# Fetching three tiles in two rounds by single-row transfers, and a layer norm in two steps, in a two-layer GIN kernel

**Trace summary.** How to read it: one execution, slowest core, us unless ns; L and a number is a source line. 1 busy time by engine, 2 the same in 40 slices (tenths; PEclk the granted TensorE clock), 3 DMA queues, 4 the chain that set the end, 5 groups by cost and what they waited for, 6 DMA issues and landing times.

```text
span 3923.2 us, 60407 instructions
## 1 busy us (share of the span) xinstructions
PE 3539.7 (90%) x12080; PEld 2133.7 (54%) x12080; DVE 1253.8 (32%) x4742; ACT 825.9 (21%) x1676; POOL 2930.8 (75%) x3083
## 2 busy tenths in 40 slices
PE   5998999899999988999889999999999999999998
PEld 4776667666666666766634444444444444444444
DVE  3222222222222222222223334343333434334343
ACT  1221222222222221222212122122121212122121
POOL 7777777777777777777567777777777777777776
PEclk9999999999999999999999999999999999999999
DMA  5444444444444444444368787787878778787886
GB/s 154 135 129 133 129 131 128 128 132 128 134 128 131 128 126 134 128 134 127 106 206 253 237 254 238 242 248 236 253 238 252 237 239 250 237 253 238 247 242 203
DMA packets 359815, 726.19 MB, mean 185 GB/s; under 512 B 131686, under 2 KB 178698, under 8 KB 359780
## 3 DMA queue, kind: packets, MB, share of 16 engines
q0 software_dynamic: 196736, 604.57, 52.0%
q1 hardware_dynamic: 154322, 114.25, 9.5%
q10 hardware_dynamic: 8722, 7.00, 0.6%
HBM read 681.49 MB, written 44.04 MB: 185 GB/s over the span
## 4 chain that ended last, share of the span: by engine, by line
POOL 65%; issue 21%; PE 9%; DMA 2%; POOLq 1%; ACTq 1%; DVE 0%; ACT 0%; SPq 0%; DVEq 0%
POOL rows L506 65%; PE a_ps L659 3%; PE sum_ps L618 3%; PE b_ps L684 2%; DMA rows<-hidden,src_idx 1%; DMA rows<-in_x,src_idx 1%; POOLq L503 1%; DMA before_cut<-in_dst 0%; PE sum_ps L631 0%; POOLq L504 0%; PE t_ps L648 0%; ACTq L331 0%; ACT zT L764 0%; ACTq L733 0%; POOLq L553 0%
## 5 line engine op out<-in xcount | busy, mean ns | idle before, releaser
L618 PE MATMUL sum_ps<-rows,onehot 128*128 128x256 f32 (+1 forms) x5260 | 1910.2, 500 | 192.8 <-DMA rows<-hidden,src_idx 95.1
L506 POOL DMA_INDIRECT rows<-hidden,src_idx x1537 | 1463.7, 952 | 500.9 <-issue 497.6
L506 POOL DMA_INDIRECT rows<-in_x,src_idx x1537 | 1465.7, 954 | 470.5 <-issue 463.0
L618 PEld LDWEIGHTS sum_ps<-rows,onehot 128*128 128x128 f32 x5260 | 940.5, 190 | 1043.4 <-DMA rows<-hidden,src_idx 520.2
L906 DVE TENSOR_SCALAR onehot<-iota,dst_rel 128x128 fp32r<-128x128 f32 x3375 | 697.2, 299 | 8.0
L954 DVE SCALAR_TENSOR_TENSOR z<-own,own_scale,sum_ps 128x256 f32<-128x256 f32 (+1 forms) x224 | 137.5, 614 | 1506.6 <-PE sum_ps L631 1493.0
L659 PE MATMUL a_ps<-aT,w1b_s 128*128 128x256 f32 x1792 | 396.0, 379 | 0.6 <-ACT aT L773 0.6
L684 PE MATMUL b_ps<-w2a_s,hT 128*128 128x512 f32 x896 | 393.8, 592 | 0.6 <-ACT hT L773 0.6
L659 PEld LDWEIGHTS a_ps<-aT,w1b_s 128*128 128x128 f32 x1792 | 340.4, 190 | 47.2 <-ACT aT L773 1.0
L684 PEld LDWEIGHTS b_ps<-w2a_s,hT 128*128 128x128 f32 x896 | 170.2, 190 | 191.3 <-issue 187.5
L659 PE MATMUL a_ps<-zT,w1a_s 128*128 128x256 f32 x896 | 228.8, 413 | 38.5 <-ACT zT L764 38.5
(11 more groups left out here) (72 smaller groups left out, 1477.3 us busy)
## 6 DMA issues: line engine op xcount, KB each, us to landing
fetched<-in_x SPq DMA_DIRECT2D x2080, 1.0 KB
fetched<-hidden SPq DMA_DIRECT2D x2080, 2.0 KB
hidden<-staged SPq DMA_DIRECT2D x112, 256.0 KB, 2.3
own<-hidden SPq DMA_DIRECT2D x112, 256.0 KB
rows<-in_x,src_idx POOLq DMA_INDIRECT x1537, 2.8
rows<-hidden,src_idx POOLq DMA_INDIRECT x1537, 4.0
fetched<-in_x ACTq DMA_DIRECT2D x1248, 1.0 KB
fetched<-hidden ACTq DMA_DIRECT2D x1248, 2.0 KB
```

The costliest lines, as they stand in the source:

```text
L506: pool.indirect_dma_start(out=rows_at(layer, j, t, t + 1), out_offset=None, in_=table[layer][0:N_NODES, :], in_offset=bass.IndirectOffsetO ...
L618: mm = nc.tensor.matmul(into, onehot[:, j % 2, 1 + t, :].bitcast(F32), tile, start=(t == 0 and not shared), stop=(cut_short and t == LAST_ ...
```

**Starting point.**

| | before |
|---|---|
| median of 3 runs | 3928.67 us (3928.24 to 3932.32) |
| the profiled execution's own time | 3924.95 us |
| its span in the profile | 3923.2 us |
| PE busy | 3539.7 us (90%) |
| POOL (GpSimd) busy | 2930.8 us (75%) |
| DVE (VectorE) busy | 1253.8 us (32%) |
| ACT (ScalarE) busy | 825.9 us (21%) |
| chain that ended last | POOL 65%, issue 21%, PE 9%, DMA 2% |
| DMA share, 2010 to 3850 us (layer 1) | 0.80, 243 GB/s |
| DMA share, 100 to 1900 us (layer 0) | 0.45, 130 GB/s |

**Reference program.**

```
def _gin_agg(h, src, dst, eps, n_nodes):
    agg = jax.ops.segment_sum(h[src], dst, num_segments=n_nodes)
    return (1.0 + eps) * h + agg

h = _gin_agg(x, src, dst, eps1, n)               # x: 12500 x 256, 200000 edges sorted by dst
h = relu(relu(h @ W1a + b1a) @ W1b + b1b)        # hidden: 12500 x 512
h = _gin_agg(h, src, dst, eps2, n)
out = relu(h @ W2a + b2a) @ W2b + b2b            # 12500 x 256
return layernorm(x + out)                        # over the 256 features, eps 1e-5
```

**Patch.** In the middle rounds, which are now taken in pairs, three tiles of a pair are fetched by single rows instead of two: tile 11 of window 2 in the odd round, and of windows 1 and 3 in the even round. Each has a buffer of its own, and they are fetched in one stream, up to a round ahead. Of each tile SyncE fetches 84 rows in layer 0 and 76 in layer 1 (80 before), in four steps per round; ScalarE fetches the other 44 or 52 (48 before), in four groups per half round in layer 0 (two before) and two in layer 1. The indices of sources and destinations are loaded by one DMA each per round instead of one per window, and GpSimd waits for them once per round. In layer 1, VectorE no longer waits for the standard deviation right behind the variance: reciprocal, shift and the scaling of the result come one window later, and VectorE scales where ScalarE did.

The core of the diff (the counts for the semaphores and the loads of the indices are left out):

```diff
-FETCH_J, FETCH_T = WINS - 1, TILES - 3
+PAIRS = (ROUNDS - 2) // 2
+FIRST, ODD, EVEN, LAST = range(4)
+PARITY = [0, 1, 0, 1]
+Round = namedtuple("Round", "kind r pair")
+FETCHED = (((ODD, 2), (EVEN, 1), (EVEN, 3)), ((ODD, 2), (EVEN, 1), (EVEN, 3)))
+FETCH_T = TILES - 3
+BUFFERS = max(len(f) for f in FETCHED)
+STREAM = (((1, 0), (2, 0), (0, 1)), ((1, 0), (2, 0), (0, 1)))
 LAST_TILES = -(-(N_EDGES - (N_WIN - 1) * SPACING) // P)
-ROWS_SEM = 16
-SP_CHUNKS = (20, 20, 20, 20)
-ACT_CHUNKS = (8, 16, 8, 16)
-SP_ROWS = sum(SP_CHUNKS)
-EARLY = 4
+ROWS_SEM = 32
+SP_ROWS = (84, 76)
+SP_STEPS = 8
+QUAD = 4
+ACT_QUADS = (((1, 3, 1, 3), (1, 3, 1, 3), (1, 3, 1, 3), (1, 3, 1, 4)), ((5, 5), (5, 5), (5, 5), (5, 4)))
+MOST_REGS = 20
...
-        fetched = sb("fetched", [P, F_HID])
-        fetch_idx = sb("fetch_idx", [1, P], I32)
-        fetch_at = sb("fetch_at", [1, P], I32)
+        fetched = sb("fetched", [P, BUFFERS, F_HID])
+        fetch_idx = sb("fetch_idx", [1, BUFFERS, P], I32)
+        fetch_at = sb("fetch_at", [1, BUFFERS, P], I32)
         high = sb("high", [P, 2, SPLIT_T * F_HID], F32R)
         low = sb("low", [P, 2, SPLIT_T * F_HID], F32R)
-        src_idx = sb("src_idx", [P, WINS, TILES], I32)
-        dst_idx = sb("dst_idx", [P, WINS, 1 + TILES], I32)
+        src_idx = sb("src_idx", [P, 2, WINS * TILES], I32)
+        dst_idx = sb("dst_idx", [P, 2, 1 + WINS * TILES], I32)
...
+        def shares(layer, p0, n, lo, hi):
+
+            of = [(b, later, p) for b, later in STREAM[layer] for p in range(p0, p0 + n)][lo * QUAD:hi * QUAD]
+            for b, later in STREAM[layer]:
+                ps = [p for tile, _, p in of if tile == b]
+                for k in range(0, len(ps), MOST_REGS):
+                    yield b, later, ps[k], len(ps[k:k + MOST_REGS])
...
-                def fetch_chunk(n):
-                    fetch_rows(sp, mybir.EngineType.SP, sum(SP_CHUNKS[:n]), SP_CHUNKS[n], layer)
-
-                def round_steps(r, next_fetch=False, last=False):
-                    round_loads(r, layer, False, (2, 3))
-                    if not last:
-                        sp.wait_ge(fetch_at_ready, fetches_to(r, layer))
-                        sp.nop(nofuse=True)
-                        fetch_chunk(0)
...
+                def fetch_first():
+
+                    sp.wait_ge(fetch_at_ready, starts_to(layer, 0, 0))
+                    sp.nop(nofuse=True)
+                    for p0 in range(0, P, MOST_REGS):
+                        fetch_rows(sp, mybir.EngineType.SP, 0, p0, min(MOST_REGS, P - p0), layer)
+
+                def fetch_step(k, i, ends):
+
+                    n = len(FETCHED[layer]) * SP_ROWS[layer] // QUAD
+                    for b, later, p0, rows_n in shares(layer, 0, SP_ROWS[layer], k * n // SP_STEPS, (k + 1) * n // SP_STEPS):
+                        if ends and later:
+                            continue
+                        if p0 == 0:
+                            sp.wait_ge(fetch_at_ready, starts_to(layer, i + later, b))
+                            sp.nop(nofuse=True)
+                            if not (ends or later):
+                                load_fetch_idx(b, i + 1, layer)
+                                if (b, later) == STREAM[layer][0]:
+                                    load_fetch_idx(0, i + 1, layer)
+                        fetch_rows(sp, mybir.EngineType.SP, b, p0, rows_n, layer)
+
+                def round_steps(rd, ends=False):
+
+                    r = rd.r
+                    steady = rd.kind in (ODD, EVEN)
+                    k = 0 if rd.kind == ODD else SP_STEPS // 2
+                    nodes = node_regs((r - 1 - r0) * WINS, 2 * WINS)
+                    if steady:
+                        fetch_step(k, rd.pair, ends)
                     sp.wait_ge(z_done, r * WINS)
                     sp.nop(nofuse=True)
-                    own_load(r, layer)
-                    store_windows(r - 1, (0,), layer)
+                    own_load(nodes[WINS:], layer)
+                    if rd.kind != LAST:
+                        load_src(r + 1 - r0, 1 - PARITY[rd.kind])
+                        load_dst(r + 1 - r0, 1 - PARITY[rd.kind])
+                    elif layer == 0:
+                        load_src(0, 0)
+                        load_dst(0, 0)
+                    store_windows(r - 1, (0,), nodes[0:], layer)
                     if layer:
-                        load_nodes(resid, F_OUT, x, (r - 1) * WINS, range(2, 2 + WINS), layer, resid_loaded)
-                    if not last:
-                        fetch_chunk(1)
-                    store_windows(r - 1, (1,), layer)
-                    if next_fetch:
-                        load_fetch_idx(r + 1, layer)
-                    if not last:
-                        round_loads(r + 1, layer, False, (0, 1))
-                        fetch_chunk(2)
-                    store_windows(r - 1, (2,), layer)
-                    if not last:
-                        fetch_chunk(3)
-                    store_windows(r - 1, (3,), layer)
-
-                with sp.Fori(r0 + 1, r0 + ROUNDS - 2) as r:
-                    round_steps(r, next_fetch=True)
-                round_steps(r0 + ROUNDS - 2)
-                round_steps(r0 + ROUNDS - 1, last=True)
-
-            sp.wait_ge(groups_summed, groups_after(2 * N_WIN - WINS))
-            sp.dma_start(dst_idx[:, 0, :], dst_tiles[:, 0:1 + TILES]).then_inc(dst_loaded[0], 16)
+                        load_nodes(resid, F_OUT, x, range(HALF, HALF + WINS), nodes[HALF:], resid_loaded)
+                    if steady:
+                        fetch_step(k + 1, rd.pair, ends)
+                    store_windows(r - 1, (1,), nodes[1:], layer)
+                    if steady:
+                        fetch_step(k + 2, rd.pair, ends)
+                    store_windows(r - 1, (2,), nodes[2:], layer)
+                    if steady:
+                        fetch_step(k + 3, rd.pair, ends)
+                    store_windows(r - 1, (3,), nodes[3:], layer)
+
+                fetch_first()
+                with sp.Fori(0, PAIRS - 1) as i:
+                    for rd in pair_rounds(layer, i):
+                        round_steps(rd)
+                for rd in pair_rounds(layer, PAIRS - 1):
+                    round_steps(rd, ends=True)
+                round_steps(last_round(layer))
...
-                def copy_products(h, j0, r):
+                def copy_products(h, j0, r, between=None):
                     for j in range(HALF):
+                        if j and between:
+                            between()
                         if r is not None:
                             act.wait_ge(stored[j0 + j], stores(r))
                         act.wait_ge(b_ready, h * HALF + j + 1)
                         nc.scalar.activation(staged[:, j0 + j, :], b_ps[:, j, :], ACT.Copy).then_inc(b_read, 1)
 
-                def normalize(h, j0):
+                def deviation(h):
                     n = h - 2 * ROUNDS
                     act.wait_ge(var_ready, n + 1)
                     nc.scalar.activation(std[:, :], var_eps[:, :], ACT.Sqrt).then_inc(std_ready, 1)
-                    act.wait_ge(shift_ready, n + 1)
-                    for j in range(HALF):
-                        y = staged[:, j0 + j, 0:F_OUT]
-                        nc.scalar.activation(y, y, ACT.Identity, scale=rstd[:, j:j + 1], bias=shift[:, j:j + 1]
-                                             ).then_inc(staged_done, 1)
-
-
-                def fetch_chunk(n):
-                    fetch_rows(act, mybir.EngineType.Activation, SP_ROWS + sum(ACT_CHUNKS[:n]), ACT_CHUNKS[n], layer)
-
-                def half_steps(h, j0, r, kind, stores_before):
+
+                def fetch_chunk(n, q, i, ends):
+
+                    sizes = ACT_QUADS[layer][q]
+                    lo = sum(sum(before) for before in ACT_QUADS[layer][:q]) + sum(sizes[:n])
+                    for b, later, p0, rows_n in shares(layer, SP_ROWS[layer], P - SP_ROWS[layer], lo, lo + sizes[n]):
+                        if ends and later:
+                            continue
+                        if p0 == SP_ROWS[layer]:
+                            act.wait_ge(fetch_at_ready, starts_to(layer, i + later, b))
+                            act.nop(nofuse=True)
+                        fetch_rows(act, mybir.EngineType.Activation, b, p0, rows_n, layer)
+
+                def half_steps(h, j0, rd, stores_before, ends=False):
 
                     a, b = 2 - j0, 3 - j0
-                    fetching = kind == STEADY
+                    steady = rd.kind in (ODD, EVEN)
+                    q = (0 if rd.kind == ODD else 2) + (0 if j0 else 1)
                     copy_transposes(h)
-                    if fetching and j0:
-                        act.wait_ge(fetch_at_ready, fetches_to(r, layer))
-                        act.nop(nofuse=True)
                     if layer == 0:
                         relu_product(h, aT, b1a_s, 0)
-                        split_high(a, r, kind)
```

(218 more changed lines are left out.)

136 lines of the change are left out of this document (76 added, 60 removed).

**Estimate beforehand.** The prediction took GpSimd's issue of gathers to bound both layers: 3928.7 us less 26 gathers x 1.257 us (32.7 us) gives 3896 us, 8 times in 10 between 3887 and 3907 us.

**Outcome.** Faster: a run takes 0.83% less time than it did.

| | before | after |
|---|---|---|
| median | 3929.21 us (3928.24 to 3932.32, 4 runs) | 3897.64 us (3893.40 to 3899.11, 4 runs) |
| ratio, with its 95% interval | | 0.9917 (0.9899 to 0.9934) |
| span of the profiled execution | 3923.2 us | 3895.9 us |
| gathers on GpSimd | 3074 | 3048 |
| ScalarE busy | 825.9 us | 765.6 us |

The kernel is 31.6 us faster, 0.83%. The page's groups of gathers (busy, mean ns of one | idle before) answer to the earlier trace rows: 13 fewer in each layer, and each costs what it did.

A forecast was written before the change was run, and what follows sets the result against it.

The forecast's parts named there:

- The bound: Both layers: GpSimd's issue of gathers sets the pace, 1.257 us each; GpSimd waited only 2.8 us for TensorE in 1700 us.
- The term: GpSimd, both layers: 26 of the 3074 gathers go, 26 x 1.257 = 32.7 us, all on the path that sets the end.
- the start, the drain between the layers and the tail: Stretches outside the gathers of the two layers: claimed to stay as they were.
- Nothing for the rest: Shorter normalization ahead of VectorE's z counted as nothing; fewer index waits on GpSimd may give another microsecond or two.
- The two queues: SyncE at 0.373 us a row: 47 and 43 us of a 68.5 us round, perhaps 6 to 10 us spare; ScalarE fills gaps.
- The prediction's strongest way to the other side: SyncE's register loads and store waits exceed a round, some 70 us a round: 3975 us; slower at all had chance 0.07.

**Why the prediction was right.**

The forecast was 3896 us (3887 to 3907), and the kernel took 3897.64 us. That it came within 2 us is in part luck, as single executions ranged from 3893.4 to 3899.1 us; the path and the size of the step were right.

The main cause is the number of gathers on GpSimd: 26 fewer, 1.257 us each. Three runs that differ in this number show it, as ratios to the kernel before. The new structure with two tiles per pair of rounds by single rows, thus with all 3074 gathers, took 0.9999 of it (0.9989 to 1.0008). With three tiles, 3048 gathers, it is 0.9917. With a fourth tile left out altogether, 3022 gathers, it was 0.9834. The steps are 0.0082 and 0.0083, 32 to 33 us for 26 gathers each. The second step put no transfers on other queues, so it is the gathers that count; and in the traces the gathers of both layers took 3862.9, 3830.4 (three tiles and the old layer norm) and 3797.9 us, 32.5 us a step.

- **The bound.** The prediction took GpSimd's issue of gathers as the pace of both layers, since GpSimd hardly ever waited for TensorE: 3.1 us in 1700 us of layer 1 before (2.8 of them for one line of TensorE), 8.9 us after, and 19.5 us in 3700 us with the fourth tile left out, each time within the 0.3 us between two gathers. TensorE's busy share of 90% was no contrary sign: with 26 gathers fewer the kernel got faster by their price, and by the same again with 52 fewer. This was right.
- **The term.** The step that was forecast, 26 x 1.257 = 32.7 us, is 31.6 us in the medians and 28.4 us in the gathers of the one pair of traces. The prediction let the start, the drain between the layers and the tail stay; in these traces they changed by +1.1, -4.0 and +4.0 us, which cancel by chance: the tail's 4 us are a fall of TensorE's clock. In the trace after, the mean interval between gathers was 1.2595 us in layer 0 and 1.2589 us in layer 1. With the layer norm put back it was 1.2576 and 1.2574 us, and with the fourth tile left out, where the new layer norm and all rows stay, 1.2577 and 1.2575 us. So the 2 ns more don't come from the rows or from VectorE's scaling; they showed in that one execution, and why stays open.
- **Nothing for the rest.** The prediction counted nothing for the layer norm and a microsecond or two at most for fewer index waits. The run with two tiles per pair bounds all that at about 0.1% either way, and the three tiles with the old layer norm put back gave 0.9922 (0.9905 to 0.9939). VectorE's wait for residual rows fell from 346.5 to 172.4 us in layer 1, with the old layer norm as well, and was worth nothing that shows: it fell with two tiles per pair too (121.9 us), where the time stayed at 0.9999. It lay on an engine that wasn't last.
- **The two queues.** The prediction priced a row on SyncE at 0.373 us with its register loads, 47 us a round in layer 0, and left SyncE 6 to 10 us a round. The path was right and the price somewhat low: as register loads it took the 1.0 us behind a group of 20 rows, but those are loads for the own rows that follow; the addresses of the 20 rows are loaded ahead of them, in 1.2 us. In the trace after, 128 rows of a round of layer 0 were issued at 0.321 us each, and their nine loads of addresses took 11.5 us: 0.41 us a row, so some 52 us for 126 rows (an estimate). So the margin was narrower than forecast in layer 0, where SyncE's full round took 64.0 us of 68.5 and 5.2 us were left in the rounds in which it waited; in layer 1 it was 7.4 us. It was enough. That there was a margin decided that this was a gain: with 16 more of each tile's rows moved from ScalarE to SyncE, at the same number of gathers, the kernel took 4011.72 us in a single run. SyncE's rows and register loads were then 59% of the chain that ended last, and VectorE's z waited up to 27.9 us for own rows that SyncE loaded too late. The prediction's strongest way to the other side, that SyncE's queue takes more than a round and sets the pace, was thus a real one, at most 24 rows per round away.

The Trainium skill ("DMA: Bandwidth & Descriptors", Issuing engines are not separate DMA queues) says that starting DMAs on several engines saves only the time that the sequencer takes to start them, which it calls usually small beside the DMA itself. The mechanism is what these runs show: the bytes stay (726.2 MB in the trace before, 728.7 MB after), and the time of issue on GpSimd is what was saved. "Small" does not hold here: a gather takes GpSimd 1.257 us, 0.95 us of them busy, against 2.9 us in layer 0 and 3.9 us in layer 1 from issue to landing (medians after), and this issue is the pace of the kernel.

**What to carry to other kernels.**

Where one engine's issue of transfers sets the pace, price the transfers per instruction on each queue that can issue them, and move work until the next queue is nearly full: here a tile's 128 single rows cost SyncE and ScalarE over 40 us of issue together (an estimate, at SyncE's 0.321 us a row without register loads) for the 1.257 us that they save on GpSimd, and it still pays, as those queues had the time. Check the margin of the receiving queue by its waits, with register loads counted in, because a queue that is a few us a round too full (here 4.3 us in one layer and 1.6 us in the other) can turn a gain of 32 us into a loss of 87 us. A wait that is halved on an engine that isn't last is no gain; a run that keeps all of a change but its main step tells that apart cheaply.

**What the runs showed of the hardware that was not expected.**

TensorE's granted clock fell from full speed to half (1.2 of 2.4 GHz) at other moments in each execution. In the profile before it was 0.50 from 1914 to 1920 us, after TensorE had done short sums between waits for rows; in the profile after, TensorE had much the same waits ahead of the drain, and its clock stayed full there. In the profile after it was 0.50 from 3880 to 3886 us, after short products between waits. In the tail this cost some 4 us: eight matmuls that took 1.99 us at full clock took 3.78 us at half. Ahead of the drain a product that took 3.72 us at full clock took 5.67 us, and the drain of that profile was 4.0 us longer, of which this explains about half.

Inside the gathers' stretches such falls cost nothing that shows: the profile with two tiles per pair had a lower mean clock than the one before (0.976 against 0.986), and its 3074 gathers took 3862.9 us against 3863.9 us. A single difference of a few us between two profiled spans of this kernel thus has to be looked for in the drain and the tail first.
